# Three transformer layers: the attention projection moved into neighbouring stages

### What does this kernel compute?

```python
def _L0_cond_ref(x, c, W_qkv, b_qkv, W_proj, b_proj, W_fc1, b_fc1, W_fc2, b_fc2, W_ada, b_ada):
    ada = jax.nn.silu(c) @ W_ada + b_ada
    shift_msa, scale_msa, gate_msa, shift_mlp, scale_mlp, gate_mlp = jnp.split(ada, 6, axis=-1)
    h = _modulate(_layernorm(x), shift_msa, scale_msa)
    x = x + gate_msa * _attention(h, W_qkv, b_qkv, W_proj, b_proj)   # softmax(q k) v, then @ W_proj + b_proj
    h = _modulate(_layernorm(x), shift_mlp, scale_mlp)
    x = x + gate_mlp * (jax.nn.gelu(h @ W_fc1 + b_fc1, approximate=True) @ W_fc2 + b_fc2)
    return x
```

### Which lines change?

The projection stage is gone. The projection of batch 0 is done in halves (`Projection.half`) among the tiles of the qkv stage of batch 1, that of batch 1 among the first turns of the MLP's norm, which takes its statistics batch by batch now. The normalisation of the last pair (`spread_last`, `invert_last`, `normalise_last`) is done in those stages too. The qkv stage of batch 1 gives two PSUM banks to the projection: `turn_ps` and `tp_ps` have one bank each there, in place of two. In the qkv stage of both batches the first quarter of `turn_heads` stands between the two halves of `qkv`. The projection's weights now lie in the tile of the second MLP weights, whose load waits for the end of the projection, and some buffers are shared or moved.

```diff
+        class Projection:
+            def __init__(self, l, b, mem, y, ps):
+                self.l, self.b, self.mem, self.y, self.ps = l, b, mem, y, ps
+                self.sets = len(ps) // 2
+            def half(self, pe, i, part):
+                if i == 0 and part == 0:
+                    pe.wait_ge(proj_loaded.sem, proj_loaded.at(16 * 34))
+                    pe.wait_ge(normalised.sem, normalised.at(0))
+                if i >= self.sets and part == 0:
+                    pe.wait_ge(gated.sem, gated.at(2 * (i - self.sets) + 2))
+                for p in range(4 * part, 4 * part + 4):
+                    for qh in range(2):
+                        r = 64 * qh
+                        mm = pe.matmul(self.ps[2 * (i % self.sets) + qh][:, 0:C], self.mem.oT[r:r + 64, p, i * P:i * P + P],
+                                       self.mem.wp[r:r + 64, p, :], start=p == 0, stop=p == H // 2 - 1)
+                if part == 1:
+                    mm.then_inc(mm_done.sem, 2)
+            def residual(self, dve, i):
+                for qh in range(2):
...
+                    dve.wait_ge(mm_done.sem, mm_done.at(2 * i + 2))
...
-        def qkv_phase(l, b, mem, val):
+        def qkv_phase(l, b, mem):
...
-                turn_ps = [bank(f"turn{l}{b}{k}", ctx) for k in range(2)]
+                spare = 2 if b == 0 else 1
+                turn_ps = [bank(f"turn{l}{b}{k}", ctx) for k in range(spare)]
                 qkv_ps = [bank(f"qkv{l}{b}{k}", ctx, (P, 2, 512)) for k in range(2)]
-                tp_ps = [bank(f"tp{l}{b}{k}", ctx) for k in range(2)]
+                tp_ps = [bank(f"tp{l}{b}{k}", ctx) for k in range(spare)]
+                if b > 0:
+                    proj = Projection(l, b - 1, mem, mem.w2r[:, H // 2:H // 2 + 2, :],
+                                      [bank(f"pp{l}{b}{k}", ctx) for k in range(2)])
...
+                    def turn_heads(pe, t, k, c):
+                        if c == 0:
+                            pe.wait_ge(qk_split.sem, qk_split.at(t + 1))
+                            pe.wait_ge(qk_dup.sem, qk_dup.at(t + 1))
+                        n = 4 * t + c
+                        if n >= spare:
+                            pe.wait_ge(tp_taken.sem, tp_taken.at(n + 1 - spare))
...
-                        for t in range(TB):
-                            qkv(pe, t, t % 2)
+                        for t in range(TB + 1):
+                            if t < TB:
+                                qkv(pe, t, t % 2, 0)
+                            if t > 0:
+                                turn_heads(pe, t - 1, (t - 1) % 2, 0)
+                            if t < TB:
+                                qkv(pe, t, t % 2, 1)
                             if t + 2 < TB:
                                 turn(pe, t + 2, t % 2)
                             if t > 0:
-                                turn_heads(pe, t - 1, (t - 1) % 2)
-                        turn_heads(pe, TB - 1, (TB - 1) % 2)
+                                turn_heads(pe, t - 1, (t - 1) % 2, 1)
+                                if b > 0:
+                                    proj.half(pe, (t - 1) // 2, (t - 1) % 2)
+                                turn_heads(pe, t - 1, (t - 1) % 2, 2)
+                                turn_heads(pe, t - 1, (t - 1) % 2, 3)
...
+                        if b > 0:
+                            mem.invert_last(dve)
...
                         for t in range(TB):
+                            if b > 0 and t > 2 and t % 2 == 1:
+                                proj.residual(dve, (t - 3) // 2)
...
-        def project_phase(l, b, mem, oT):
...
-        def mlp_phases(l, experts):
+        def mlp_phases(l, experts, mem):
...
                         @block.sync
                         def _(sp):
+                            mem.spread_last(sp)
                             load_up(sp, 0)
                             sp.wait_ge(pool_done.sem, pool_done.at(2))
+                            sp.wait_ge(mm_done.sem, mm_done.at(TB))
                             load_down(sp, 0)
                         @block.tensor
                         def _(pe):
                             pe.wait_ge(pool_done.sem, pool_done.at(2))
-                            with pe.Fori(0, NT // 2) as i:
-                                for k in range(2):
-                                    turn(pe, 2 * i + k, k)
+                            turn(pe, 0, 0)
+                            turn(pe, 1, 1)
+                            for t in range(2, NT):
+                                if t - 2 < TB // 2:
+                                    proj.half(pe, t - 2, 0)
+                                    proj.half(pe, t - 2, 1)
+                                turn(pe, t, t % 2)
...
                         @block.vector
                         def _(dve):
-                            deviations(dve, None, (0, NT))
+                            deviations(dve, None, (0, TB), 0, 0)
                             normalise(dve, 0, 0, 0)
                             normalise(dve, 1, 1, 1)
...
+                            mem.invert_last(dve)
+                            for t in range(NT):
                                 split(dve, t, t % 2)
+                                if t + 2 == TB:
+                                    deviations(dve, None, (TB, NT), TB, 1)
+                                if t + 2 < NT:
+                                    normalise(dve, t + 2, t + 2, t % 2)
+                                if t < TB // 2:
+                                    proj.residual(dve, t)
```

More of the change, by code:

```diff
@@ L169, in build @@
         ident = sb("ident", [P, P])
-        m_rot = sb("m_rot", [P, B, 3, C])
         cw = sb("cw", [P, NT, EXPERTS])
@@ L176, in build @@
         sel_den = sb("sel_den", [P, 4])
+        turning = ExitStack()
+        m_rot = sb("m_rot", [P, B, 3, C], ctx=turning)
         with nc.Block() as block:
@@ L722, in split_weights, with deviations @@
             return split, passed
-        def deviations(dve, act, tiles):
+        def deviations(dve, act, tiles, before=0, turn=0):
             t0, t1 = tiles
@@ L729, in deviations @@
                     dve.bn_aggr(mv[:, t, :], stats[:, t, :]).then_inc(stats_in.sem, 1)
-                dve.wait_ge(std_ready.sem, std_ready.at(1))
+                dve.wait_ge(std_ready.sem, std_ready.at(turn + 1))
                 dve.reciprocal(rstd[:, t0:t1], std[:, t0:t1]).then_inc(rstd_ready.sem, 1)
-                dve.wait_ge(rstd_ready.sem, rstd_ready.at(1))
+                dve.wait_ge(rstd_ready.sem, rstd_ready.at(turn + 1))
             if act is not None:
-                act.preload_act_table(ACT.Sqrt)
-                act.wait_ge(stats_in.sem, stats_in.at(t1 - t0))
+                if turn == 0:
+                    act.preload_act_table(ACT.Sqrt)
+                act.wait_ge(stats_in.sem, stats_in.at(before + t1 - t0))
                 act.activation(std[:, t0:t1], mv[:, t0:t1, 1], ACT.Sqrt, bias=eps_col[:, 0:1]).then_inc(std_ready.sem, 1)
         def norm_stages(ctx, l, ki, xn, m, turn_ps, hi_at, lo_at, third_at, reused):
+            banks = len(turn_ps)
             def normalise(dve, t, tile, k):
@@ L751, in turn @@
                 pe.wait_ge(normed.sem, normed.at(t + 1))
-                pe.wait_ge(modulated.sem, modulated.at(t - 1))
+                pe.wait_ge(modulated.sem, modulated.at(t + 1 - banks))
                 for s in range(3):
                     n = RA if s == 2 else P
-                    mm = pe.transpose(turn_ps[k][0:n, s * P:s * P + P], xn[:, k, s * P:s * P + n], ident[:, :])
+                    mm = pe.transpose(turn_ps[t % banks][0:n, s * P:s * P + P], xn[:, k, s * P:s * P + n], ident[:, :])
                 mm.then_inc(turned.sem, 1)
@@ L762, in modulate @@
                     n = RA if s == 2 else P
-                    a = act.activation(m[0:n, k, s, :], turn_ps[k][0:n, s * P:s * P + P], ACT.Identity,
+                    a = act.activation(m[0:n, k, s, :], turn_ps[t % banks][0:n, s * P:s * P + P], ACT.Identity,
                                        scale=modc[0:n, l, ki + 1, s, b:b + 1], bias=modc[0:n, l, ki, s, b:b + 1])
@@ L794, in __init__, with receive @@
                 self.l = l
-                self.raw = sb(f"wqr{l}", [P, 3, 3 * C], ctx=ctx)
+                self.oT = sb(f"oT{l}", [P, H // 2, 512], ctx=ctx)
+                self.w2r = sb(f"w2r{l}", [P, NF + 1, C], ctx=ctx)
+                self.wp = self.w2r[:, 0:H // 2, :]
+                self.o_sb = sb(f"o_sb{l}", [P, 2, 512], ctx=ctx)
+                self.sums = sb(f"sums{l}", [P, 16], ctx=ctx)
+                self.inv = sb(f"inv{l}", [P, 16], ctx=ctx)
+                self.inv_b = sb(f"inv_b{l}", [P, 512], ctx=ctx)
+            def receive(self, ctx):
+                self.raw = sb(f"wqr{self.l}", [P, 3, 3 * C], ctx=ctx)
             def claim(self, ctx):
@@ L800, in claim @@
                 self.ks = sb(f"ks{l}", [P, H // 2, L], F32R, ctx=ctx)
```

(161 more changed lines are left out.)

### What did one profiled run look like?

One profiled execution on the slowest core, in us unless ns is written; L12 is line 12 of the kernel. 1 busy time (PEld: TensorE's weight loads), 2 busy tenths in 40 slices (PEclk: granted clock), 3 DMA queues, 4 the chain that ended last, 5 costly groups with the idle time before them and its releaser, 6 DMA issues. The chain is left out here.

```text
span 3061.8 us, 49753 instructions
## 1 busy us (share of the span) xinstructions
PE 2536.5 (83%) x18390; PEld 1690.0 (55%) x18390; DVE 1975.6 (65%) x3852; ACT 1301.2 (42%) x2643; POOL 152.0 (5%) x298
## 2 busy tenths in 40 slices
PE   6467579978985987997898588989896897799678
PEld 3346353354334965335433388989895333533378
DVE  1467569747948546983794565454657993799364
ACT  1000038834873113783487311111114584478421
POOL 0000000010000000001000000000001001100000
PEclk9965589987996998998799699999998798889789
DMA  4100000000001000000000110010000000000100
GB/s 146 46 1 0 3 7 9 17 8 1 13 20 39 0 17 9 9 14 11 1 13 20 39 39 19 20 40 0 1 14 12 5 13 16 1 6 17 50 1 31
DMA packets 49385, 55.97 MB, mean 18 GB/s; under 512 B 24170, under 2 KB 38716, under 8 KB 48913
## 3 DMA queue, kind: packets, MB, share of 16 engines
q1 hardware_dynamic: 49202, 53.51, 6.2%
HBM read 49.50 MB, written 2.75 MB: 17 GB/s over the span
## 5 line engine op out<-in xcount | busy, mean ns | idle before, releaser
L1222 DVE TENSOR_REDUCE mx<-row_ps 128x2 f32<-128x1024 f32 x768 | 918.6, 1221 | 78.7 <-PE row_ps L1125 74.6
L1203 ACT ACTIVATE pr<-cps 128x512 f32<-128x512 f32 x1536 | 826.0, 600 | 162.3 <-PE cps L1144 139.2
L1125 PE MATMUL row_ps<-ks,qs 54*128 54x512 f32 x1536 | 472.0, 497 | 50.5 <-DVE mx L1222 44.9
L1144 PE MATMUL cps<-qs,ks 56*128 56x512 f32 x1536 | 505.5, 489 | 6.5 <-ACT pr L1203 2.9
L1158 PE MATMUL o_ps<-pr,val 128*32 128x256 f32 (+1 forms) x5760 | 484.4, 411 | 0.0
L1144 PEld LDWEIGHTS cps<-qs,ks 56*128 56x128 f32 x1536 | 211.9, 191 | 338.8 <-ACT pr L1203 271.5
L1460 ACT ACTIVATE g<-up 128x512 f32<-128x512 f32 (+1 forms) x240 | 133.3, 555 | 557.5 <-PE up L789 550.1
L787 PE MATMUL up<-hh,w1h 128*128 (+1 forms) x864 | 250.5, 290 | 66.3 <-DVE w L716 66.3
L1125 PEld LDWEIGHTS row_ps<-ks,qs 54*128 54x128 f32 x1536 | 193.6, 207 | 126.8 <-DVE mx L1222 118.3
L1483 PE MATMUL dn<-w2h,gh 128*128 128x288 f32 x864 | 255.4, 296 | 0.0
L1484 PE MATMUL dn<-w2l,gh 128*128 128x288 f32 x864 | 255.0, 295 | 0.0
(11 more groups left out here) (254 smaller groups left out, 3287.2 us busy)
## 6 DMA issues: line engine op xcount, KB each, us to landing
inv_b<-inv_d SPq DMA_DIRECT2D x192, 64.0 KB, 2.0
w2r<-in_fc_w SPq DMA_DIRECT2D x6, 1296.0 KB
w1r<-in_fc_w SPq DMA_DIRECT2D x12, 576.0 KB
wa<-in_ada_w SPq DMA_DIRECT2D x6, 864.0 KB
wv<-in_rot_W SPq DMA_DIRECT2D x3, 1536.0 KB
sums<-o_sb SPq DMA_DIRECT2D x192, 2.0 KB, 1.7
wqr<-in_qkv_w SPq DMA_DIRECT2D x6, 432.0 KB
w1r<-in_fc_w SPq DMA_DIRECT2D x18, 144.0 KB
```

Source lines behind the costliest of these rows:

```text
L1125: mm = pe.matmul(row_ps[half][:, h, :], qs[r:r + KD, p, t * P:t * P + P], ks[r:r + KD, p, half * 512:half * 512 + 512], start=True, stop=True)
L1144: pe.matmul(col_ps[n % 3][:, :], ks[r:r + KA, p, kt * P:kt * P + P], qs[r:r + KA, p, qh * 512:qh * 512 + 512], start=True, stop=True).then ...
L1203: act.activation(pr[:, c % 3, e, :], col_ps[n % 3][:, :], ACT.Exp).then_inc(col_free.sem, 1)
L1222: dve.tensor_reduce(mx[:, p % 2, :, t, half], row_ps[half][:, :, :], AX_X, ALU.max).then_inc(rowmax.sem, 1)
```

### What were the times without the change?

| what | value |
|---|---|
| time, median of 3 runs | 3065.37 us (3064.13 to 3066.14) |
| the profiled execution's own time | 3063.61 us |
| span in the trace | 3061.8 us |
| TensorE busy | 2536.5 us (83%) |
| VectorE busy | 1975.6 us (65%) |
| ScalarE busy | 1301.2 us (42%) |
| GpSimd busy | 152.0 us (5%) |
| mean granted TensorE clock | 0.872 of full |
| projection in one stage (layer 0, batch 0) | TensorE 17.73 us in 128 instructions |
| gate, add, statistics of one tile, VectorE | three operations of 0.44 to 0.46 us |

### What was predicted before the run?

It took the seams to be bound by a chain, not an engine's throughput. Three times 30.5 and 7 off (112 us), three times 26, twice 3 and 8 on (92 us), about 20 us less: 3046 us, range 3012 to 3078.

### Faster or slower?

Slower: a run takes 0.86% more time than it did.

The changed kernel is slower: 3092.68 us (median of 8 runs, 3084.16 to 3102.89) against 3065.76 us for the kernel before (8 runs, 3062.28 to 3075.82), a ratio of 1.0086 with an interval of 1.0064 to 1.0107. Its profiled execution took 3099.31 us.

The account below looks back on a forecast made before the run.

Parts of the forecast that it names:

- The seams save about 30.5 us each: Between batch 0's last output copy and the next qkv stage: the change removes about 30.5 of 31.8 us, three times.
- The MLP's norm saves about 7 us in each layer: In the MLP's norm: the last pair's 11.4 us of VectorE residual work overlaps other work, about 7 us less per layer.
- The second qkv stages cost 25 to 28 us each: In batch 1's qkv stages: a tile goes from 6.0 to 9 to 9.5 us, adding 25 to 28 us a stage.
- the two waits: In a second-stage tile, TensorE waits for ScalarE: some 2 us after the product, 0.9 between the last two quarters.
- the 9 to 9.5 that were written: Forecast time in us of one tile in a second qkv stage, with projection work and one bank for turned heads.
- The moved quarter costs 3 us in a first stage of layers 0 and 1, and perhaps 8 in layer 2: In batch 0's qkv stages: the first quarter between product halves adds about 3 us, perhaps 8 in layer 2.
- the 14 that the sum held: The forecast's cost in us for the moved quarter in the first qkv stages: twice 3 and 8.
- no longer fills the wait on ScalarE: In the first qkv stages: the moved quarter stops filling that wait, about 3 us, perhaps 8 in layer 2.
- If a tile of every second stage takes over 11 us, it ends slower, at about 3085 us: Second qkv stages: single bank and lowered TensorE clock give tiles over 11 us, about 3085 us; slower had chance 0.22.
- the two mis-sized terms: The forecast's added costs: three times 26 us in second qkv stages, twice 3 and 8 us in first ones.

### Why was the prediction wrong?

The main cause of the measured loss: moving batch 0's projection into the qkv stages made those six stages 137.7 us longer in the trace (386.4 to 524.1), more than the 121.3 us that were saved elsewhere (92.8 at the three seams that it removed, 22.6 around the MLPs with their merged norm, 5.9 in the attention stages). What turned the gain into a loss is the move of the first quarter of the turned heads in between the two halves of the qkv product. It cost 44.2 us: with it alone undone, the kernel took 3038.12 us, 0.9881 of the kernel before (0.9837 to 0.9925, by nine runs of it made at that time, whose median was 3078.85 us).

Nearly all of the rest is the second stages, which with that quarter put back were still 31.0, 31.1 and 31.2 us longer than before, 93.3 in all. Layer 0's tile there can be followed at the full clock: 6.0 us before; 6.4 with the quarter moved, batch 0's projection left out and two banks; 8.6 with one bank; 10.0 with the projection as well. So the single bank cost 2.2 us a tile, the projection's own work 1.4 and the moved quarter 0.4. With the projection left out, going from two banks to one cost 74.4 us in the three stages (208.6 to 283.0), but that includes a lower clock, which the changed kernel, with the projection in the waits, had less of. The parts don't simply add up: in layer 2's second stage the moved quarter cost 14.5 us beside one bank and the projection (114.6 and 100.1), and 22.3 with two banks and no projection (91.2 and 68.9 before). No run keeps the projection and both banks, and none separates the bank of the turned heads from that of the turned x; the waits that the trace shows are for the heads'.

- *The seams save about 30.5 us each.* Right: 92.8 us in the three layers.
- *The MLP's norm saves about 7 us in each layer.* Right: with batch 1's half of the change alone the span was 19.6 us shorter, and layer 0's tail 6.9 us.
- *The second qkv stages cost 25 to 28 us each.* Too low: 34.4, 34.4 and 45.6. The cause that was named, each quarter waiting for ScalarE, is the right one, and the two waits were nearly met: 2 and 0.9 us were forecast, 1.73 and 0.69 measured. With the moved quarter put back, a tile of layer 0 took 9.57 us, little more than the 9 to 9.5 that were written (the forecast's own terms, 6.0 us with its wait of 0.86 replaced by 2 and 0.9, and 1.9 to 2.2 of projection, come to 9.9 to 10.2). But the stage grew by 31.0 us and not by eight times 3.6: from the copy of the last tile's values to its end it took 15.5 us (696.90 to 712.36) in place of 5.9 (707.10 to 712.99). The moved quarter was not priced in these stages and cost 3.4, 3.2 and 14.5 us.
- *The moved quarter costs 3 us in a first stage of layers 0 and 1, and perhaps 8 in layer 2.* This is the step that failed. Layers 0 and 1 were right (3.1 and 3.4), layer 2 was 16.9, and in all six stages it cost 44.2 us in place of the 14 that the sum held: 30 of the 46 us by which the stages were priced too low. The second stages without it, 93.3 in place of 78, are the other 15. The reason was seen in half: the quarter can only be turned once VectorE and GpSimd have split the heads, and so it "no longer fills the wait on ScalarE". But it also stands ahead of the second half of the next product. In the steady tiles of layer 2 TensorE stops for 1.65 us there, the square of the next product comes only behind that half, and the next split waits for that square: 8.97 us a tile in place of 6.71. In that layer's second stage it also lengthened the first tiles: from the first square to the third took 24.1 us (2609.52 to 2633.63) and 18.0 with the quarter put back (2559.85 to 2577.84).
- *If a tile of every second stage takes over 11 us, it ends slower, at about 3085 us.* It did end slower, but not by that way, and that 3085 lies near 3092.68 is luck: a tile took about 10.0 us in layers 0 and 1, and 10.7 in layer 2 while the clock was full. There the clock fell only late (granted 1.00 from 2634 to 2666 us, 0.80 from 2666 to 2695), and two tiles took 12.4 and 13.2 us. The sum needed no lower clock to turn: the two mis-sized terms, 114.4 for the 78 us of the second stages and 23.3 for the 14 of the first, take the forecast from 20 us faster to 26 slower. That this is close to the 27 us between the medians is luck too, since the savings were 121 us and not 112.

Of the 27 us between the medians, a part is probably not the change's. In its profiled execution the start of the kernel, which both kernels share, took 19.2 us longer (393.1 us in place of 373.9). Without the start the two profiled executions differ by 16.4 us, and the fastest of the eight runs of each by 21.9 (3084.16 and 3062.28). How much of the medians' difference the start makes in the other runs was not measured, since only profiled executions show it.

The Trainium skill, in "TensorE: Matmul & The Clock Gate", section "HAM oscillation — how this bites in real kernels", tells of a kernel in which a second PSUM buffer gave no further gain. In this kernel a second bank is worth 2.2 us of a tile of 8.6, since four quarters of a tile pass through it, one behind the other, to an engine that is late for the first of them (TensorE waits 1.73, 0.69 and 0.69 us for it with one bank, 1.30 us once with two).

### What carries over to other kernels?

Before an instruction of an in-order engine is moved ahead, follow what it waits for round the loop: a wait is hidden only behind work that doesn't itself feed that wait, and here the second half of the product fed the next tile's split. When work is merged into a stage, price the buffers that it takes apart from the work itself: in layer 0, at the full clock, the projection added 1.4 us to a tile and the bank that was taken for it 2.2. When work is taken out to see what it costs, look at the granted clock too, since the stage without it may run at a lower one. The gain of a removed seam is read off the timeline easily; the stage that takes the work in needs its loop written out wait by wait, and the waits added up, for every form of the stage: layer 2, with its longer chain, was where the estimate broke.

### What was not expected of the hardware?

The untouched start has two lengths. Four of the six profiled kernels begin layer 0's first qkv stage at 373.3 to 373.9 us, two at 393.1 and 395.1. Eight groups of six narrow products tell them apart. In the kernel before:

```profile
141.63 4.87 PE L602 MATMUL wide<-wv,s_thirds 96*2 x6
147.25 2.74 PE L602 MATMUL wide<-wv,s_thirds 96*2 x6
```

and in the changed one:

```profile
141.28 5.28 PE L603 MATMUL wide<-wv,s_thirds 96*2 x6
147.96 5.28 PE L603 MATMUL wide<-wv,s_thirds 96*2 x6
```

In the changed kernel seven of the eight groups take 5.28 us; in the kernel before every group from the second on takes 2.74, a factor of 1.93, nearly that between the clock's two levels. The row of the granted clock doesn't show it (it prints 1.00 from 141 to 185 us for the slow execution and 0.91 for the fast one), so it is read from the durations. Nor is this the only such place: from 300 to 373 us it prints 0.50 in the kernel before and 1.00 in the kernel with two banks and no projection of batch 0, and in both the same six products take 1.22 us. A granted clock is safe to read only where the durations agree, as they do in the qkv stages (0.66 and 1.12 us for one quarter). The instructions ahead of these groups are the same in the two kernels. In two kernels that differ from the changed one only in their qkv stages (the first quarter put back; batch 0's projection left out) the fast form appeared (starts of 373.3 and 373.8 us), so the change as such doesn't bring the slow one. That it varies between executions of one kernel is not shown, since each start was traced once; it would fit that the eight runs of the changed kernel lie up to 18.7 us apart, and nine further runs of the kernel before lay between 3056.63 and 3085.13 us. What decides it stays open. The Trainium skill, in "TensorE: Matmul & The Clock Gate", section "What's actually happening", says that the same kernel can meet the rise of the clock at different points in different runs; the durations of the two starts would fit that, with 19 to 22 us between them here.

The second surprise is what leaving the projection out gave back. With one bank it saved only 10.8 us in three stages: tiles of layer 0 that kept the full clock fell from 9.98 to 8.60 us, but others took 10 to 11.4, as the granted clock of those stages fell from 0.94, 0.94 and 0.82 to 0.83, 0.82 and 0.67.
